# RWKV tiles handed on in two halves of 256 columns, layer norms transposed by row blocks, and new orders for the four engines

## The chip, the cores and the metric

The kernel runs on all 8 NeuronCores of one Trainium2 chip. Each core takes 2 of 16 sequences and runs the same program; nothing is exchanged between cores. The time is device microseconds of the slowest core. In what follows PE is the matmul engine (TensorE) and PEld its weight load, DVE is VectorE, ACT ScalarE, POOL GpSimd and SP the engine that starts the transfers.

## The reference

Input is `x` of 16 sequences, 256 positions, 256 channels, all in float32. Four blocks follow each other, each fed with a layer norm (no gain or offset) of the running `x` and added to it:

```python
x = x + attention(layernorm(x))      # 16 heads of 128, 4 key/value heads, q and k normed, rotary, causal
x = x + ffn(layernorm(x))            # down(silu(gate(x)) * up(x)), hidden 1024
x = x + rwkv(layernorm(x))
x = x + ffn(layernorm(x))            # the same weights again

def rwkv(x):
    h = layer_norm(x, ln1_g, ln1_b); hh = time_shift(h)          # hh: h of the position before
    k, v, r = (mix(h, hh, m) @ W.T for each of Wk, Wv, Wr)       # mix = h * m + hh * (1 - m)
    x = x + (sigmoid(r) * wkv(k, v)) @ Wo.T
    h = layer_norm(x, ln2_g, ln2_b); hh = time_shift(h)
    kv = silu(mix(h, hh, cm_mk) @ Wkey.T) @ Wval.T
    return x + sigmoid(mix(h, hh, cm_mr) @ Wcr.T) * kv
```

## The kernel before

All activations of a core stay on chip: `x` as 128 rows by 4 row blocks (2 sequences of 2 blocks) by 256 columns. A matmul in float32 is made of three passes over a rounded part ("hi") and a rest ("lo"): hi x hi, lo x hi, hi x lo (`products`, L204). So each operand goes through the engines as a pair: ACT rounds it (`..hi` stages), DVE or POOL takes the rest (`..lo` stages), and PE waits for the rest.

The work is cut into stages, named kind.number.part, and each engine runs its own list of them, written out by hand at the top of the file (`TENSOR_ORDER`, `SCALAR_ORDER`, `GPSIMD_ORDER`, `VECTOR_ORDER`). An engine works strictly down its list; a stage waits on semaphores for its inputs and for the buffers it writes. Kinds in `SHARED` may stand in DVE's list or in POOL's. Between neighbouring engines nothing but these waits sets the order.

First comes attention for 8 pairs of head group and sequence (stages `project`, `turnq`, `scores`, `exps`, `turnp`, `sums`, `out`), then the FFN of the two sequences (`fturn`, `up`, `silu`, `gate`, `hhi`, `hlo`, `down`; numbers 0 and 1), then RWKV for sequences 0 and 1, then the FFN again (numbers 2 and 3). The rows of the normed `x` are turned by PE against an identity (`turn`, L565) before each of them: `turnx`, `fturn`, `rturn`.

RWKV of one sequence s, in its order of dependence:

- `fadd.s` adds the FFN's output to `x` (L1115); `rstat.s` takes mean and variance; `rroot` is a power on POOL (L967); `ryhat.s` applies them (`apply`, L1021); `rturn.s.0` on PE; `rshift.s.0` writes `hT` (L893)
- `diff.s.0` (L490) is the difference to the position before; `mix.s.0` to `mix.s.2` (L1144) are the inputs of k, r and v; `mixhi` rounds them (L903), `mixlo` takes the rest (L470)
- `proj.s.0` to `proj.s.2` are k, r and v. `floor.s` (L1152), `wexp.s` (L908, L909), `rtanh.s` (L915), then `gr.s` (L1161), `ge.s` (L1165) and `o.s` (L1172) make the weighted value, `ohat.s` and `orest.s` (L920, L475) split it, `rout.s` multiplies by Wo
- `yadd.s` (L1179) adds it and measures it, `yroot.s` (L971), `yhat.s` (L1021), `rturn.s.1`, `rshift.s.1`, `diff.s.1`, `mix.s.3` and `mix.s.4`, `key.s.0` to `key.s.3`, `val.s.0` to `val.s.3`, `cr.s`, `gain.s`

`proj.s.0`, `proj.s.1` and so on each fill one PSUM bank of 512 columns (5 banks in turn, `take_bank`). All these tiles are 128 partitions by 2 x 256 elements, and every stage handles its tile whole: one wait, then one instruction of 512 columns or two of 256 of which the last signals. `warm.n` stages are n matmuls on zeros into a bank that nobody reads (L771); 49 stand in the first 45 us and 16 in the RWKV stage.

ACT's functions come from tables: it has to load one when it goes from exponentials to SiLU or back. `project.t.u` fills one of two banks, so it waits for `normalise` of two stages before it.

Of the kernel before, what the change touches and what calls it, by code (L numbers as in the profile page):

```python
# [1276 lines left out]
```

## Time and profile before

| | us |
|---|---|
| median of 3 runs | 278.87 |
| lowest, highest | 278.01, 306.63 |
| the profiled execution | 278.27 |
| its slowest core's span (core 2) | 276.5 |
| spans of the 8 cores | 273.8 to 276.5 |

| engine | busy us | share of the span |
|---|---|---|
| PE | 260.4 | 94% |
| DVE | 214.5 | 78% |
| ACT | 180.5 | 65% |
| POOL | 115.8 | 42% |

The profile is of one execution, on its slowest core; times in it count from the span's start. A row of a timeline gives the start, the duration and the instruction, with its line, output and inputs, and in brackets how long the engine had been idle before and what released it. An engine's pipeline overlaps, so a duration is somewhat longer than the distance to the next start.

### The profile page before, as it was taken

To read this page: it belongs to the slowest core of one execution; us is meant where nothing else is said; L and a number is where in the kernel's file an instruction comes from. 1 tells how busy PE (TensorE), PEld (TensorE's weight loads), DVE (VectorE), ACT (ScalarE), POOL (GpSimd) and SP (SyncE) were. 2 spreads that over 40 slices of the span, in tenths; PEclk is the share of its full clock that TensorE was granted. 3 is DMA by queue.
4 is the path that set the end of the run, shared out by engine and by line. 5 is a ranking of instruction groups with operands and counts; after the bars stand their busy time and mean duration, and the time that the engine had idled before them with its cause. 6 is when DMAs were issued, how large, how long until landed. Compare 5 with 4: busy or idle time off the path is not lost.

```text
span 276.5 us, 5495 instructions; the slowest of 8 cores (273.8 to 276.5 us)
## 1 busy us (share of the span) xinstructions
PE 260.4 (94%) x1921; PEld 234.7 (85%) x1921; DVE 214.5 (78%) x442; ACT 180.5 (65%) x593; POOL 115.8 (42%) x119
## 2 busy tenths in 40 slices
...
DMA packets 5290, 13.85 MB, mean 50 GB/s; under 512 B 656, under 2 KB 1936, under 8 KB 5264
## 3 DMA queue, kind: packets, MB, share of 16 engines
...
## 4 chain that ended last, share of the span: by engine, by line
PE 75%; DVE 10%; ACT 7%; issue 3%; DMA 2%; POOL 1%; SPq 0%; ACTq 0%
PE bank L204 63%; PE bank L607 5%; PE bank L634 4%; ACT sq L819 2%; DMA wg_raw<-w_group 2%; ACT qn L840 2%; DVE csum L991 1%; PE bank L565 1%; ACT probs L865 1%; DVE wg_lo L448 1%; DVE probs L1077 1%; PE bank L620 1%; PE bank L771 1%; ACT qT_hi L808 1%; DVE wg_raw L996 1%
## 5 line engine op out<-in xcount | busy, mean ns | idle before, releaser
L204 PE MATMUL bank<-xT_hi,fw_hi 128*128 128x256 f32 x128 | 36.2, 283 | 0.0
L204 PE MATMUL bank<-xT_lo,fw_hi 128*128 128x256 f32 x128 | 35.9, 280 | 0.0
L204 PE MATMUL bank<-xT_hi,fw_lo 128*128 128x256 f32 x128 | 35.9, 280 | 0.0
L865 ACT ACTIVATE probs<-bank,negmax 128x128 f32<-128x128 f32 (+1 forms) x64 | 28.4, 508 | 4.5 <-DVE negmax L1064 4.4
L879 ACT ACTIVATE f_h<-bank 128x256 f32<-128x256 f32 x32 | 12.2, 383 | 26.7 <-PE bank L204 24.3
L958 POOL TENSOR_TENSOR rstd<-ve,half 128x4 f32<-128x4 f32 (+1 forms) x24 | 28.0, 1169 | 1.9
L819 ACT ACTIVATE sq<-bank 128x128 bf16<-128x128 f32 x80 | 23.1, 362 | 7.2 <-PE bank L204 7.2
L1111 DVE TENSOR_TENSOR f_h<-f_h,bank 128x256 f32<-128x256 f32 x32 | 13.3, 417 | 18.4 <-ACT f_h L879 18.4
L204 PE MATMUL bank<-wg_hi,xT_hi 128*128 128x512 f32 (+1 forms) x64 | 23.4, 366 | 3.2 <-DVE xT_lo L1036 2.5
L840 ACT ACTIVATE qn<-bank,rstd 128x128 f32<-128x128 f32 x80 | 25.1, 448 | 0.5 <-DVE v_lo L1044 0.5
L204 PEld LDWEIGHTS bank<-xT_hi,fw_hi 128*128 128x128 f32 x128 | 24.1, 188 | 0.1
L204 PEld LDWEIGHTS bank<-xT_lo,fw_hi 128*128 128x128 f32 x128 | 24.1, 188 | 0.1
L204 PEld LDWEIGHTS bank<-xT_hi,fw_lo 128*128 128x128 f32 x128 | 24.1, 188 | 0.0
L485 POOL TENSOR_TENSOR f_h_lo<-f_h,f_h_hi 128x256 fp32r<-128x256 f32 x10 | 8.9, 891 | 35.0 <-ACT f_h_hi L884 35.0
L204 PE MATMUL bank<-wg_lo,xT_hi 128*128 128x512 f32 (+1 forms) x64 | 22.1, 346 | 0.0
L204 PE MATMUL bank<-wg_hi,xT_lo 128*128 128x512 f32 (+1 forms) x64 | 22.1, 345 | 0.0
L884 ACT CAST f_h_hi<-f_h 128x256 fp32r<-128x256 f32 x32 | 12.9, 405 | 12.7 <-PE bank L204 8.3
L819 ACT ACTIVATION_READ_ACCUMULATOR sq<-bank 128x1 f32 x80 | 20.4, 294 | 0.0
L771 PE MATMUL bank<-idle 128*128 128x512 bf16 x65 | 19.1, 448 | 1.3 <-POOL deps L975 1.3
L204 PE MATMUL bank<-qT_hi 128*128 128x128 f32 (+1 forms) x64 | 20.2, 316 | 0.0
L1036 DVE TENSOR_TENSOR pT_lo<-bank,pT_hi 128x512 fp32r<-128x512 f32 x24 | 16.2, 683 | 4.5 <-ACT pT_hi L808 4.5
L204 PE MATMUL bank<-fw_hi,f_h_hi 128*128 128x256 f32 x64 | 18.3, 286 | 0.3 <-DVE f_h_lo L485 0.3
...
## 6 DMA issues: line engine op xcount, KB each, us to landing
...
```

The lines of the kernel that those rows point to most:

```text
L204: mm = pe.matmul(out, lhs[a], rhs[b], start=first and n == 0, stop=last and n == 2, skip_group_check=True)
L607: return pe.matmul(o, src, ident[:, :], start=clear, stop=False, is_transpose=True, skip_group_check=True)
L634: mm = pe.transpose(bank[:, h * P:(h + 1) * P], src, ident[:, :])
L771: pe.matmul(G[0][:, :] if tail else W[:, :], idle[:, 0:P], idle[:, :], start=True, stop=True, skip_group_check=True)
L819: a = act.activation(sq[:, u, h * D:(h + 1) * D], bank[:, at:at + D], ACT.Square, accum_out=ssum[:, u, h:h + 1])
L840: a = act.activation(qn[:, u, h * D:(h + 1) * D], bank[:, at:at + D], ACT.Copy, scale=rstd[:, u, h:h + 1])
L865: a = act.activation(probs[:, u, h * keys:(h + 1) * keys], bank[:, h * keys:(h + 1) * keys], ACT.Exp, bias=negmax[:, r:r + 1], accum_out=r ...
L879: act.activation(f_h[:, t % 2, :], G[t % 2][:, 0:SEQ], ACT.Silu).then_inc(silu, 1)
L884: act.copy(f_hs[0][:, d % 2, :], f_h[:, d % 2, :]).then_inc(h_hi, 1)
L958: pool.tensor_tensor(rstd[:, u, 0:n], ve[:, u, 0:n], half[:, 0:n], ALU.pow).then_inc(rstd_ready, 1)
L1036: dve.tensor_tensor(lo, turn_bank(use)[:, 0:width], hi.bitcast(F32), ALU.subtract).then_inc(turned_lo[use[0]], 1)
L1111: dve.tensor_tensor(h, h, G[t % 2][:, SEQ:2 * SEQ], ALU.mult).then_inc(h_made, 1)
```

## The change

- `diff`, `mixlo`, `orest`, and on ACT `mixhi`, `ohat`, `rtanh`, and on DVE `gr`, `ge` and `o` now do their tile in two pieces of 256 columns (k = 0 and 1); each piece waits for its own input piece and signals by itself. `rshift` and `mix`, which already were two instructions, signal after each.
- On PE `proj`, `rout`, `key` and `cr` run over k outside and over the output halves inside, and wait for each half of their input before its matmuls. The count of matmuls is the same.
- A layer norm signals after each of its two row blocks, and `turn` goes by row blocks, waiting for each.
- The four orders are new throughout. Transfers are issued as before.

The lists differ in nearly every line; the diff shows those around the stages spoken of here, and the edits of functions in part (the same edit recurs in `o_rest`, `receptance`, `weigh`, `shifted`, `r_tanh`, `o_round`, `mix`, and the other waits follow the new counts).

```diff
@@ -50,7 +50,8 @@
 
 SHARED = ("wglo", "wolo", "fwlo", "rwlo", "mixlo", "orest", "klo", "hlo", "diff", "xyadd", "wgsum", "tables", "first",
           "second", "biased", "rotate")
-STEPS = {"tables": 5}
+STEPS = {"tables": 5, "diff": NK, "mixlo": NK, "orest": NK}
+HALVES = True
 TURN_KINDS = ("turnx", "turnq", "turnp", "sums")
 CONSTS = 2
 U = 3
...
-    warm.11 turnx.0 warm.11 project.0.0 project.0.1 warm.7 turnx.1 project.0.2 project.1.0 warm.9 warm.2
...
-    turnq.7.2 out.5 turnp.6.0 turnp.6.1 scores.7.0 turnp.6.2 scores.7.1 fturn.0 sums.6.0 sums.6.1 up.0.0
-    scores.7.2 up.0.1 out.6 turnp.7.0 turnp.7.1 turnp.7.2 up.0.2 up.0.3 down.0.0 sums.7.0 down.0.1 sums.7.1
...
-    down.1.5 proj.0.0 down.1.6 down.1.7 proj.0.1 proj.0.2 rturn.1.0 warm.4.1 warm.8.1 rout.0 proj.1.0 warm.4.1
-    rturn.0.1 proj.1.1 proj.1.2 key.0.0 key.0.1 key.0.2 rout.1 key.0.3 cr.0 val.0.0 rturn.1.1 val.0.1 val.0.2
...
+    warm.11 turnx.0 warm.2 warm.11 turnx.1 project.0.0 project.0.1 warm.5 warm.9 project.0.2 project.1.0 warm.2
...
+    turnp.6.0 turnp.6.1 scores.7.0 turnp.6.2 fturn.0 scores.7.1 sums.6.0 up.0.0 scores.7.2 up.0.1 sums.6.1
+    up.0.2 turnp.7.0 out.6 down.0.0 turnp.7.1 turnp.7.2 up.0.3 sums.7.0 sums.7.1 down.0.1 up.0.4 out.7 down.0.2
...
+    down.1.6 down.1.7 proj.0.1 proj.0.2 warm.4.1 rturn.1.0 rout.0 warm.8.1 warm.4.1 proj.1.0 rturn.0.1 proj.1.1
+    proj.1.2 key.0.0 key.0.1 key.0.2 rout.1 key.0.3 val.0.0 cr.0 rturn.1.1 val.0.1 val.0.2 val.0.3 key.1.0
...
-    rwhi.0 fxhi.0 ohi.6.0 exps.7.0 ohi.6.1 exps.7.1 exps.7.2 silu.0.0 silu.0.1 hhi.0.0 rwhi.1 phi.7.0 phi.7.1
...
+    silu.0.0 ohi.6.0 exps.7.1 hhi.0.0 ohi.6.1 phi.7.0 exps.7.2 silu.0.1 hhi.0.1 phi.7.1 phi.7.2 rwhi.1 rwhi.2
...
-    lnroot.0 wglo.0.1 lnroot.1 power.0.0 power.0.1 first.0.0 first.0.1 power.0.2 power.1.0 power.1.1 power.1.2
...
+    lnroot.0 lnroot.1 power.0.0 power.0.1 power.0.2 power.1.0 second.1.0 power.1.1 power.1.2 rotate.1.0
...
-    gate.1.7 mixlo.0.1 hlo.1.7 floor.0 mixlo.0.2 fadd.1 rstat.1 gr.0 ryhat.1 ge.0 o.0 diff.1.0 orest.0 mix.1.0
-    mix.1.1 yadd.0 mix.1.2 yhat.0 floor.1 mixlo.1.1 diff.0.1 mix.0.3 ry.1 mixlo.0.3 xyadd.0 gr.1 ge.1 o.1
-    mix.0.4 orest.1 mixlo.0.4 yadd.1 klo.0.0 klo.0.1 yhat.1 klo.0.3 klo.0.2 diff.1.1 mix.1.3 mixlo.1.3 gain.0
-    mix.1.4 fstat.2 mixlo.1.4 fxhat.2 klo.1.0 fxlo.2 gate.2.0 klo.1.1 hlo.2.0 gate.2.1 klo.1.2 gate.2.2 gate.2.3
...
+    mix.0.2 hlo.1.4 mixlo.0.0 hlo.1.5 mixlo.0.2 gate.1.6 ry.0 hlo.1.6 gate.1.7 mixlo.0.1 hlo.1.7 floor.0 fadd.1
+    rstat.1 gr.0 ge.0 ryhat.1 o.0 orest.0 diff.1.0 mix.1.0 yadd.0 mix.1.1 mix.1.2 mixlo.1.1 yhat.0 floor.1
+    mixlo.1.2 diff.0.1 mix.0.3 mixlo.0.3 gr.1 ge.1 mix.0.4 o.1 orest.1 klo.0.0 ry.1 yadd.1 klo.0.1 yhat.1
+    xyadd.0 klo.0.2 klo.0.3 diff.1.1 mix.1.3 mixlo.1.3 gain.0 fstat.2 fxhat.2 klo.1.0 mix.1.4 mixlo.1.4 fxlo.2
+    gate.2.0 xyadd.1 gate.2.1 klo.1.2 hlo.2.1 klo.1.3 gate.2.2 gain.1 gate.2.3 hlo.2.2 fstat.3 gate.2.4 hlo.2.3
...
@@ -337,8 +338,8 @@
             if kind == "fturn":
                 return x_split, n + 1
             if kind == "proj":
-                return rs[n][("floored", "tanh", "o_made")[q]], 1
-            name, count = {"rturn": ("hT_ready", q + 1), "rout": ("y_added", 1), "key": ("s_made", q + 1), "cr": ("tanh", 2),
+                return rs[n][("floored", "tanh", "o_made")[q]], (1, NK, NK)[q]
+            name, count = {"rturn": ("hT_ready", NK * (q + 1)), "rout": ("y_added", 1), "key": ("s_made", q + 1), "cr": ("tanh", NK + 1),
                            "val": ("u_made", 1)}[kind]
             return rs[n][name], count
...
+        def part_of(kind, n, part, k):
+
+            semaphore, count = split(kind, n, part)
+            return semaphore, count - NK + k + 1
         def mix_rest(eng, s, m):
-            eng.wait_ge(rs[s]["mix_hi"], m + 1)
             place = mixs[s][PLACE_MIX[m]]
-            eng.tensor_tensor(place[1][:, :, :], mixf[s][:, SLOT_MIX[m], :, :], place[0][:, :, :].bitcast(F32),
-                              ALU.subtract).then_inc(split("mixlo", s, m)[0], 1)
+            for k in range(NK):
+                eng.wait_ge(rs[s]["mix_hi"], NK * m + k + 1)
+                eng.tensor_tensor(place[1][:, k, :], mixf[s][:, SLOT_MIX[m], k, :], place[0][:, k, :].bitcast(F32),
+                                  ALU.subtract).then_inc(split("mixlo", s, m)[0], 1)
...
         def unshifted(eng, s, c):
-            eng.wait_ge(rs[s]["hT_ready"], c + 1)
-            eng.tensor_tensor(diff[s][:, :, :], hT[s][:, :, 1:SEQ + 1], hT[s][:, :, 0:SEQ],
-                              ALU.subtract).then_inc(split("diff", s, c)[0], 1)
+            for k in range(NK):
+                eng.wait_ge(rs[s]["hT_ready"], NK * c + k + 1)
+                eng.tensor_tensor(diff[s][:, k, :], hT[s][:, k, 1:SEQ + 1], hT[s][:, k, 0:SEQ],
...
-                    turn(xhat[s], take_turn_bank(("turnx", s, 0))).then_inc(turned["turnx"], 1)
-
-                def turn(src, bank):
-                    for k in range(NK):
-                        for b in range(NB):
+                    turn(xhat[s], take_turn_bank(("turnx", s, 0)), ln_x, s).then_inc(turned["turnx"], 1)
+
+                def turn(src, bank, ready, count):
+
+                    for b in range(NB):
+                        pe.wait_ge(ready, NB * count + b + 1)
+                        for k in range(NK):
                             mm = pe.transpose(bank[:, (k * NB + b) * P:(k * NB + b + 1) * P],
                                               src[:, b, k * P:(k + 1) * P], ident[:, :])
                     return mm
...
                 def project_mix(s, m):
-                    pe.wait_ge(*split("mixlo", s, m))
                     pe.wait_ge(*split("rwlo", m // 2))
                     o = take_bank("proj", s, m)
-                    for c in range(NK):
-                        for k in range(NK):
+                    for k in range(NK):
+                        pe.wait_ge(*part_of("mixlo", s, m, k))
+                        for c in range(NK):
                             mm = products(pe, o[:, c * SEQ:(c + 1) * SEQ], [p[:, k, c * P:(c + 1) * P] for p in w_proj[m]],
-                                          [p[:, k, :] for p in mixs[s][m]], k == 0, k == NK - 1)
+                                          [p[:, k, :] for p in mixs[s][m]], k == 0 and c == 0, k == NK - 1)
                     mm.then_inc(rs[s]["proj"], 1)
 
-                def by_rows(o, lhs, rhs):
-                    for b in range(NB):
-                        for k in range(NK):
+                def by_rows(o, lhs, rhs, *ready):
+                    for k in range(NK):
+                        pe.wait_ge(*part_of(*ready, k))
+                        for b in range(NB):
                             mm = products(pe, o[:, b * HID:(b + 1) * HID], [p[:, k, b * P:(b + 1) * P] for p in lhs],
-                                          [p[:, k, :] for p in rhs], k == 0, k == NK - 1)
+                                          [p[:, k, :] for p in rhs], k == 0 and b == 0, k == NK - 1)
                     return mm
...
                 def hi_mix(s, m):
                     r = rs[s]
-                    act.wait_ge(r["mixed"], m + 1)
                     if m > 2:
                         act.wait_ge(r["proj"], m - 2)
-                    act.copy(mixs[s][PLACE_MIX[m]][0][:, :, :], mixf[s][:, SLOT_MIX[m], :, :]).then_inc(r["mix_hi"], 1)
+                    for k in range(NK):
+                        act.wait_ge(r["mixed"], NK * m + k + 1)
...
-                def apply(dst, src, mv, root):
+                def apply(dst, src, mv, root, made):
                     for b in range(NB):
-                        a = dve.tensor_scalar(dst[:, b, :], src(b), mv[:, b, 0:1], root[:, b:b + 1], ALU.subtract, ALU.mult)
-                    return a
+                        dve.tensor_scalar(dst[:, b, :], src(b), mv[:, b, 0:1], root[:, b:b + 1], ALU.subtract,
+                                          ALU.mult).then_inc(made, 1)
 
...
                 def o_in(s, _):
                     r = rs[s]
-                    dve.wait_ge(r["weighed"], 1)
                     dve.wait_ge(r["proj"], 3)
                     dve.wait_ge(*split("mixlo", s, 1))
-                    dve.tensor_tensor(flat(mixf[s][:, SLOT_O, :, :]), bank_of("proj", s, 2)[:, :], flat(ri[s][:, :, :]),
-                                      ALU.mult).then_inc(r["o_made"], 1)
+                    for k in range(NK):
+                        dve.wait_ge(r["weighed"], k + 1)
+                        dve.tensor_tensor(mixf[s][:, SLOT_O, k, :], bank_of("proj", s, 2)[:, k * SEQ:(k + 1) * SEQ],
+                                          ri[s][:, k, :], ALU.mult).then_inc(r["o_made"], 1)
 
                 def add_y(s, _):
```

## Rows read from the trace of the kernel before

**Rows 1.** Busy time by stretch, core 2: us, each engine busy (instructions), TensorE clock, DMA
```profile
20.00:62.00 42.00, 40.76 (x267) 32.84 (x265) 39.46 (x67) 42.00 (x173) 33.84 (x35) 1.00 0.26 85
62.00:189.00 127.00, 126.03 (x976) 118.63 (x975) 110.21 (x212) 93.43 (x324) 61.11 (x56) 1.00 0.12 36
189.00:210.00 21.00, 17.35 (x125) 14.13 (x124) 18.71 (x49) 11.66 (x19) 5.81 (x5) 1.00 0.00 1
210.00:276.50 66.50, 62.88 (x527) 62.35 (x525) 33.84 (x83) 26.61 (x59) 10.99 (x12) 0.99 0.03 9
```

**Rows 2.** Timeline of PE, 196 to 210 us: start, duration, instruction [idle before, releaser]
```profile
196.61 2.75 PE L771 MATMUL bank<-idle 128*128 128x512 bf16 x12
199.28 0.39 PE L204 MATMUL bank<-rw_hi,mix_hi 128*128 128x256 f32 x1
...
202.07 0.39 PE L204 MATMUL bank<-mix_hi,rw_hi 128*128 128x256 f32 x1 [1.14 <-POOL mix_lo L470]
...
206.38 0.39 PE L204 MATMUL bank<-mix_hi,rw_hi 128*128 128x256 f32 x1 [1.02 <-DVE mix_lo L470]
...
209.50 0.39 PE L204 MATMUL bank<-mix_hi,rw_hi 128*128 128x256 f32 x1
```

**Rows 3.** Timeline of DVE, 191 to 204 us
```profile
191.93 0.69 DVE L1115 TENSOR_TENSOR x<-bank,x 128x512 f32<-128x512 f32 x1
...
195.33 0.73 DVE L1021 TENSOR_SCALAR yh<-x,r_mv,r_rstd 128x256 f32<-128x256 f32 x2 [0.59 <-POOL r_rstd L967]
...
197.93 0.69 DVE L490 TENSOR_TENSOR yh<-hT 128x512 f32<-128x512 f32 x1 [0.54 <-ACT hT L893]
198.54 0.69 DVE L475 TENSOR_TENSOR mix_lo<-mixf,mix_hi 128x512 fp32r<-128x512 f32 x1
199.14 1.67 DVE L1144 SCALAR_TENSOR_TENSOR mixf<-yh,cols,hT 128x256 f32<-128x256 f32 x4
200.97 0.69 DVE L1179 SCALAR_TENSOR_TENSOR y<-bank,y 128x512 f32<-128x512 f32 x1 [0.16 <-PE bank L204]
...
203.91 0.73 DVE L1021 TENSOR_SCALAR yh<-y,r_mv,r_rstd 128x256 f32<-128x256 f32 x2 [0.19 <-POOL r_rstd L971]
```

**Rows 4.** Timeline of ACT, 196 to 198 us
```profile
196.88 1.02 ACT L893 ACTIVATE hT<-bank,cols 128x256 f32<-128x256 f32 x2 [2.94 <-PE bank L565]
```

**Rows 5.** Groups by shape, whole span: line, engine, form, count, busy us, mean ns, idle
```profile
L884 ACT CAST f_h_hi<-f_h 128x256 fp32r<-128x256 f32 x32 | 12.9, 405 | 12.7 <-PE bank L204 8.3 <-DVE f_h L1111 4.3
...
L485 DVE TENSOR_TENSOR f_h_lo<-f_h,f_h_hi 128x256 fp32r<-128x256 f32 x22 | 9.2, 420 | 3.3 <-ACT f_h_hi L884 3.3
...
L485 POOL TENSOR_TENSOR f_h_lo<-f_h,f_h_hi 128x256 fp32r<-128x256 f32 x10 | 8.9, 891 | 35.0 <-ACT f_h_hi L884 35.0
...
L903 ACT CAST mix_hi<-mixf 128x512 fp32r<-128x512 f32 x10 | 6.2, 620 | 9.6 <-DVE mixf L1144 9.6
```

**Rows 6.** Cores: span, mean granted TensorE clock
```profile
core 2: 276.5 us, clock 0.986
...
core 6: 275.9 us, clock 1.000
```

**Rows 7.** Busy time from 16 to 17 us, core 2
```profile
16.00:17.00 1.00, 1.00 (x3) 0.81 (x4) 1.00 (x4) 0.35 (x1) 0.38 (x1) 0.50 1.10 193
```

**Rows 8.** Timeline of DVE, 62 to 65 us
```profile
62.64 2.35 DVE L1077 TENSOR_TENSOR probs<-probs,rinv 128x1024 f32<-128x1024 f32 x1
```

**Rows 9.** Timeline of DVE, 139 to 143 us
```profile
139.16 0.69 DVE L1082 TENSOR_TENSOR x<-bank,x 128x512 f32<-128x512 f32 x1
...
141.96 0.74 DVE L1021 TENSOR_SCALAR f_xhat<-x,f_mv,f_rstd 128x256 f32<-128x256 f32 x2 [0.23 <-POOL f_rstd L963]
```

**Rows 10.** Timeline of PE at 142.75 us
```profile
142.75 0.66 PE L565 MATMUL bank<-ident,f_xhat 128*128 128x128 f32 x4
```

**Rows 11.** Timeline of ACT, 149.8 to 152 us: a table load and what follows
```profile
149.85 1.28 ACT L879 ACT_TABLE_LOAD   x1
151.15 0.66 ACT L879 ACTIVATE f_h<-bank 128x256 f32<-128x256 f32 x2
```

More of the change, by code:

```diff
@@ L117 @@
+    down.3.6 down.3.7
 """)
 SCALAR_ORDER = stages_of("""
[L119 to L122 removed]
@@ L152 @@
[L152 to L153 removed]
+    lnroot.0 lnroot.1 power.0.0 power.0.1 power.0.2 power.1.0 second.1.0 power.1.1 power.1.2 rotate.1.0
+    rotate.1.1 power.2.0 power.2.1 rotate.1.2 second.2.1 power.2.2 power.3.0 first.2.2 second.2.2 power.3.1
+    wglo.2.1 second.3.1 power.3.2 second.3.0 first.3.1 power.4.0 first.3.0 rotate.3.2 wglo.3.0 power.4.1
@@ L154 @@
+    power.4.2 second.4.1 power.5.0 first.5.0 power.5.1 power.5.2 first.5.1 second.5.1 rotate.5.0 power.6.0
+    first.5.2 power.6.1 rotate.5.2 second.6.1 power.6.2 power.7.0 rotate.6.1 power.7.1 power.7.2 rotate.7.0
+    first.7.1 second.7.2 rotate.7.1 wolo.3 rotate.7.2 fwlo.2 froot.0 rwlo.0 rwlo.2 froot.1 hlo.0.6 rroot.0.0
+    rroot.0.1 diff.0.0 rroot.1.0 rroot.1.1 mixlo.1.0 yroot.0 mixlo.0.4 yroot.1 froot.2 klo.1.1 hlo.2.0 froot.3
+    hlo.3.3 hlo.3.5
 """)
 VECTOR_ORDER = stages_of("""
-    lnstat.0 wgsum.0.0 lnx.0 wgcen.0.0 lnstat.1 wgcen.0.1 wglo.0.0 wgsum.1.0 wgsum.1.1 xlo.0 wgcen.1.0 scaled
@@ L182 @@
-    hlo.2.2 gate.2.4 gain.1 hlo.2.3 fstat.3 gate.2.5 hlo.2.4 fxhat.3 gate.2.6 fxlo.3 gate.2.7 hlo.2.7 gate.3.0
-    gate.3.1 fadd.2 gate.3.2 gate.3.3 gate.3.4 hlo.3.3 gate.3.5 hlo.3.4 gate.3.6 gate.3.7 hlo.3.6 hlo.3.7 fadd.3
+    lnstat.0 wgsum.0.0 lnx.0 wgcen.0.0 lnstat.1 wgcen.0.1 wglo.0.0 lnx.1 wglo.0.1 xlo.0 wgsum.1.0 scaled
+    wgcen.1.0 tables.0 tables.1 wgsum.1.1 xlo.1 second.0.0 second.0.1 first.0.0 wgcen.1.1 first.0.1 vlo.0
+    rotate.0.0 rotate.0.1 wgsum.2.0 wgcen.2.0 first.0.2 second.0.2 wglo.1.1 rotate.0.2 qlo.0.0 wgsum.2.1 qlo.0.1
@@ new lines @@
+    qlo.5.2 second.6.0 vlo.6 rinv.4.1 norm.4.1 olo.3.1 maxima.5.0 second.6.2 plo.4.0 maxima.5.1 rotate.6.0
+    first.6.1 first.6.2 plo.4.1 plo.4.2 rotate.6.2 maxima.5.2 rinv.5.0 fwlo.4 olo.4.0 second.7.0 olo.4.1
+    rinv.5.1 norm.5.0 add.3 qlo.6.0 first.7.0 norm.5.1 qlo.6.1 qlo.6.2 second.7.1 vlo.7 plo.5.0 plo.5.1 plo.5.2
+    maxima.6.0 first.7.2 maxima.6.1 rinv.6.0 olo.5.0 olo.5.1 maxima.6.2 norm.6.0 qlo.7.0 qlo.7.1 qlo.7.2
+    rinv.6.1 norm.6.1 add.5 fstat.0 plo.6.0 fxhat.0 maxima.7.0 fxlo.0 rinv.7.0 plo.6.1 gate.0.0 plo.6.2
```

198 lines of the change are left out of this document (95 added, 103 removed).

## The prediction

> **What bounds the kernel now.** I read the busy time by stretch first. From 62 us on the matmul engine (PE) is the bound: it is busy for 126.03 of 127 us up to 189, then for 17.35 of 21.00 up to 210, then for 62.88 of 66.50 with the store at the end in it [rows 1]. Before that it is ScalarE (ACT): from 20 to 62 us it is busy 42.00 of 42.00, DVE 39.46 [rows 1]. So the change can win in two places: before 62 us, by what ACT has to do before PE's queue is full, and between 189 and 210, where PE idles 3.65 us and also runs 16 filler matmuls.
>
> The timeline of PE shows that second place. Filler runs at 196.61; `rout.0` starts at 199.28; `proj.1.0` starts at 202.07 after a wait of 1.14 us, `proj.1.1` at 206.38 after 1.02, `key.0.0` at 209.50 [rows 2]. From 209.50 PE has enough queued, so what counts is how early `key.0.0` starts. Behind each start stands a chain from DVE over ACT and back, in tiles of 512 columns [rows 3, 4].
>
> **The change: halves.** No engine's arithmetic grows, PE's count of matmuls is the same and so is the filler (65, of which 16 stand in this stage). Split are 24 tiles per run: 4 differences, 10 rests of mixes, 2 of o, 2 each of gate, weighting and product on DVE or GpSimd (22 tiles), and the tanh of r on ACT (2), besides ACT's 12 roundings. A 256-column piece takes 0.42 us on DVE, 0.41 on ACT, 0.89 on GpSimd; a 512-column rounding 0.62 on ACT [rows 5], a 512-column DVE tile 0.69 [rows 3]. Two pieces of 256 back to back take 0.73 [rows 3], so a split costs DVE from 0.04 (0.73 - 0.69) to 0.15 (2 x 0.42 - 0.69). About nine of them fall between 189 and 210: 0.4 to 1.4 us, against 2.29 us in which DVE idles there (21.00 - 18.71 [rows 1]). I take 0.04 to 0.07 each and count it in the steps below; if that cover is gone it goes onto the path.
>
> **Walk through 191 to 210 us**, on the clock of the trace. `fadd.1` starts at 191.93 [rows 3]; `mixlo.0.2` moves from in front of it, but PE's last down product allows only 0.1 us earlier. The statistics and GpSimd's root are untouched, so `ryhat.1` starts about 195.25 instead of 195.33 [rows 3]. Then, in the new order:
> - `o.0`, rounding, rest: the first half is ready after 195.95 + 0.35 (product) + 0.41 + 0.42 = about 197.2, where the old rest ran from 198.54 to 199.23 behind `diff.1.0` [rows 3]. `rout.0` starts at 197.3, not 199.28: 2.0 us earlier. It ends at 198.7: 12 matmuls take 1.4 us, as the 24 of `proj.1.1` and `proj.1.2` fill the time from 206.38 to 209.50 but for a short gap [rows 2].
> - `hT` now stands behind ACT's rounding of o: first half 197.1 to 197.65, second to 198.1, where both were done at 197.90 [rows 4]. First halves of difference, mix, rounding, rest on GpSimd: 198.1, 198.95, 199.4, 200.35 (0.42, 0.42 after a second difference of 0.42, 0.41, 0.89 [rows 5]). `proj.1.0` could start at 200.35 instead of 202.07. Between it and `rout.0` stand 12 fillers now, 2.75 us by the old 12 [rows 2], so it starts at 201.4 and ends at 202.8. That is harmless: PE's next data come later.
> - `yadd.0` follows `rout.0`: 199.3 instead of 200.97 [rows 3], statistics done at 201.3. But the new order puts `mix.1.1`, `mix.1.2` and `mixlo.1.1` (1.67 for four mix pieces [rows 3], then 0.7) in front of `yhat.0`, so that starts at 203.5, not 203.91 [rows 3]. Its transposes go by row blocks and start after the first piece, at 203.95, and end at 204.6.
> - `proj.1.1` at 204.6 instead of 206.38 [rows 2]: its rest is ready at 203.5. `proj.1.2` ends at 207.4, its rest moved from GpSimd to DVE and done at 205.6.
> - `key.0.0` needs `hT` (205.3), the difference behind DVE's queue (206.0), the mix (206.75), a rounding that waits behind both exponentials on ACT (207.05 to 207.45) and the rest (207.9): PE starts it at 207.95 instead of 209.50, **1.55 us earlier**.
>
> After that my walk finds no wait of PE up to the second FFN: `orest.1` is ready at 211.6 for `rout.1` at 212.2, `klo.0.1` at 216.4 for `val.0.1` at 218.3, `mixlo.1.3` at 221.8 for `key.1.0` at 222.5. `fturn.2` may wait 0.3 and `fturn.3` as much. I take **-1.6 us** for the stage; bounds 0 (DVE is the limit) and -3.65 (all the idle time goes).
>
> **Entry of the first FFN.** `fturn.0` moves in front of `scores.7.1`, which gives it 0.9 us less cover. `add.5` starts at 139.16, `fxhat.0` at 141.96 behind GpSimd's root, and nothing here starts earlier; PE reached the transposes at 142.75, at once with the data [rows 9, 10]. Now it reaches them at 141.8, waits until 142.45 for the first block and ends at 143.05. The old order was past both stages at 143.16, the new one is past both at 143.95, as `scores.7.1` still has to run: **+0.7 us**, from 0 to +1.0.
>
> **Two more table loads.** `silu.0.0` now stands between `exps.7.0` and `exps.7.1`, `silu.0.1` behind `exps.7.2`. The old order had one load here, 1.28 us [rows 11]; the new one has three: 2.56 us more on ACT. Walked through, `exps.7.2` ends at 153.3; `down.0.0`, which waits for it, is due at 154.5, and `norm.7.1` is done at 154.7 for transposes due at 155.2. So the loads are hidden with 0.5 us to spare: 0, and +2.1 (2.56 - 0.5) if they are not.
>
> The row shows the next activation 0.02 us after the load's end (149.85 + 1.28, then 151.15) [rows 11]: no drain. The Trainium skill (ScalarE: Activation LUTs, What ACT_TABLE_LOAD costs) counts 1.28 us for the load and 1.38 for a drain, 2.66 per switch; by that the two extra switches would take 5.3 us of ACT, and the two ahead of `exps.7.2` would be 2.8 us later than I walked, against a margin of 0.5. I go by the row.
>
> **The start.** Two effects. First, on core 2 PE's clock stood at half (0.50) while it made the first projection [rows 7]; PE had idled before it. The new order puts two fillers and the second sequence's transposes in that gap. Core 6 kept the full clock and ended at 275.9 against 276.5 [rows 6], so without the drop the slowest core gains **0.6 us** (0 to 0.6). Second, ACT's queue: up to `exps.1.2`, on which PE's last wait before 189 hangs, the new order leaves out a 512-column and a 256-column copy (0.6 + 0.4, at most 1.0 [rows 5]) and has `wghi.1.0` behind the first square in place of `xhi.1`, 0.2 dearer (768 columns against 512, by the same slope). The norm behind it took 2.35 us [rows 8]. On the other side DVE takes over `first.0.0`, `first.0.1` and `wglo.0.1` from GpSimd, some 2 us, with 2.54 us of idle time (42.00 - 39.46 [rows 1]). I take **-0.4 us**; bounds -1.3 (all of PE's idle time there, 42.00 - 40.76) and +2.0 (all that DVE took over).
>
> **Sum.** -1.6 + 0.7 + 0 - 0.6 - 0.4 = -1.9 us. The profiled execution took 278.27 us (span of its slowest core 276.5, 1.8 around it), so it would be 276.4. The median of the runs is 0.6 above it, 278.87, which gives 277.0.
>
> **Rivals.**
> - *More is won.* The reordering takes PE's waits at 20 to 62 us as well, and the stage gives all its idle time: -3.65 - 1.3 - 0.6 = -5.5, 273.3 us. For it: idle time is there in rows. Against: DVE is busy 18.71 of 21 us. Chance 0.14.
> - *Halves bring nothing.* DVE is the limit between 189 and 210; the splits at 0.15 each and the waits between pieces use up the 2.29 us, and a half only waits in its queue. Then -0.4 - 0.6 + 0.7 + 0.3: 278.9 us. Chance 0.18.
> - *Slower: the table loads land on the path.* They sit ahead of `exps.7.1` and `exps.7.2`; past the margin of 0.5 us each us of delay is one of PE, through `norm.7.1` or `down.0.0`. All of it: +2.1, against -1.9 for the rest: 279.1 us. From a delay of 2.4 us the kernel is slower. Chance 0.12; the page's drain would be this case with 2.3 us: 279.3.
> - *DVE becomes the limit before 62 us.* +2.0 in place of -0.4: 279.4 us. Chance 0.10.
>
> The forecast has 0.46. The range, 8 in 10, is 274.0 to 280.3: it takes in the three rivals around no change and part of the first. About 2% is what a measurement of this kernel can tell from none, 5.6 us: faster by more only at the end of the first rival, 0.08; slower by more only if both last ones come together and grow, 0.03; within, 0.89.
>
> **What would show it.** Right: `rout.0`'s matmuls 1.5 to 2 us earlier against the end of `proj.0.2`, `key.0.0` about 1.5 us earlier against it, a wait of about 0.6 us at `fturn.0`, three table loads between 143 and 155 us with no wait of PE behind them, clock at 1.0 in the first projection. Wrong: a new wait on `probs` near 155, DVE without idle time in the RWKV stage and mixes queued behind each other, or waits of PE between 62 and 189 where there were none, as I walked that stretch only at its end.

## The result and the profile after

The median went from 278.01 to 276.41 us over 7 runs each; the ratio of the times is 0.9952, with a 95% interval of 0.994 to 0.9963. One of the seven runs before, at 306.63 us, was in a slower state of the chip, and the ratio is of the runs outside it. The profiled execution took 276.86 us, its slowest core spans 274.5 (276.5 before), and DVE and ACT are each busy some 4.5 us longer, POOL 16 us shorter, PE 1.7 shorter.

| | before, us busy | after, us busy |
|---|---|---|
| PE | 260.4 | 258.7 |
| DVE | 214.5 | 219.1 |
| ACT | 180.5 | 185.0 |
| POOL | 115.8 | 99.7 |

The same stretches as [rows 1], core 2 after the change:

```profile
20.00:62.00 42.00, 38.76 (x255) 31.78 (x255) 39.88 (x68) 41.14 (x169) 29.51 (x31) 1.00 0.26 85
62.00:189.00 127.00, 125.82 (x974) 118.73 (x974) 111.61 (x218) 96.48 (x324) 54.88 (x55) 1.00 0.13 37
189.00:210.00 21.00, 18.44 (x137) 15.72 (x137) 19.69 (x62) 13.15 (x27) 3.89 (x5) 1.00 0.01 2
210.00:274.50 64.50, 60.40 (x507) 59.83 (x505) 34.77 (x89) 25.53 (x61) 7.42 (x9) 1.00 0.03 9
```

PE is still the bound from 62 us on (125.82 of 127 us). In the RWKV stage it idles 2.56 us, where it idled 3.65. Its timeline there, against [rows 2]:

```profile
195.06 0.67 PE L575 MATMUL bank<-ident,yh 128*128 128x128 f32 x4 [0.18 <-DVE yh L1034]
196.67 0.36 PE L205 MATMUL bank<-rw_hi,mix_hi 128*128 128x256 f32 x1 [0.94 <-DVE mix_lo L483]
...
198.17 2.76 PE L780 MATMUL bank<-idle 128*128 128x512 bf16 x12
200.58 0.47 PE L205 MATMUL bank<-mix_hi,rw_hi 128*128 128x256 f32 x1
...
203.14 0.67 PE L575 MATMUL bank<-ident,yh 128*128 128x128 f32 x4 [0.80 <-DVE yh L1034]
203.57 0.36 PE L205 MATMUL bank<-mix_hi,rw_hi 128*128 128x256 f32 x1
...
207.21 0.36 PE L205 MATMUL bank<-mix_hi,rw_hi 128*128 128x256 f32 x1 [0.57 <-DVE mix_lo L477]
```

`rout.0` starts at 196.67 (199.28 before), `proj.1.0` at 200.58 right behind the filler, with its data ready (202.07, after a wait of 1.14), `key.0.0` at 207.21 (209.50). DVE behind it, against [rows 3]:

```profile
191.22 0.69 DVE L1128 TENSOR_TENSOR x<-bank,x 128x512 f32<-128x512 f32 x1 [0.42 <-PE bank L205]
...
194.51 0.73 DVE L1034 TENSOR_SCALAR yh<-x,r_mv,r_rstd 128x256 f32<-128x256 f32 x2
195.16 0.75 DVE L1189 TENSOR_TENSOR mixf<-bank,ri 128x256 f32<-128x256 f32 x2
196.10 0.76 DVE L483 TENSOR_TENSOR mix_lo<-mixf,mix_hi 128x256 fp32r<-128x256 f32 x2 [0.19 <-ACT mix_hi L933]
196.87 0.88 DVE L499 TENSOR_TENSOR yh<-hT 128x256 f32<-128x256 f32 x2
197.67 0.88 DVE L1157 SCALAR_TENSOR_TENSOR mixf<-yh,cols,hT 128x256 f32<-128x256 f32 x2
198.46 0.68 DVE L1196 SCALAR_TENSOR_TENSOR y<-bank,y 128x512 f32<-128x512 f32 x1
...
202.59 0.73 DVE L1034 TENSOR_SCALAR yh<-y,r_mv,r_rstd 128x256 f32<-128x256 f32 x2
```

The rest of o now runs at 196.10 in two pieces, ahead of `diff.1.0` at 196.87. Before it stood behind it.

The start of a core's work varies: `turnp.6.0` starts between 136.25 and 138.96 us on the eight cores before. So I cut the span at three points of PE's timeline that have the same work ahead of them in each kernel, and take the mean of the 8 cores. The two middle columns agree on all cores of these two kernels to 0.1 us; the first does not.

| kernel | `turnp.6.0` starts | to `proj.0.0` | from there to `key.0.0` | from there to the end | sum |
|---|---|---|---|---|---|
| before | 137.55 | 49.95 | 20.63 | 67.03 | 275.16 |
| after | 137.02 | 50.66 | 19.03 | 66.93 | 273.64 |
| difference | -0.53 | +0.71 | -1.60 | -0.10 | -1.52 |

So in this pair of executions the attention gains half a microsecond, the entry of the FFN loses 0.7, and the RWKV stage gains 1.7.

### The profile page after: what moved, and what is told of

Same layout as the page of the kernel before. It is cut to its first block, busy times and chain, and to the rows that moved or that the text cites. A ratio compares the mean times of both kernels' runs of the same rounds, so it can differ in the third digit from the quotient of the medians.

```text
span 274.5 us, 5530 instructions; the slowest of 8 cores (272.6 to 274.5 us)
## 1 busy us (share of the span) xinstructions
PE 258.7 (94%) x1918; PEld 233.2 (85%) x1921; DVE 219.1 (80%) x471; ACT 185.0 (67%) x609; POOL 99.7 (36%) x112
## 4 chain that ended last, share of the span: by engine, by line
PE 64%; ACT 12%; DVE 6%; DMA 5%; issue 4%; POOL 4%; SPq 3%; ACTq 0%; DVEq 0%; POOLq 0%
PE bank L205 56%; DMA fw_raw<-w_ffn 5%; PE bank L617 3%; ACT sq L828 3%; ACT qn L849 2%; PE bank L644 2%; ACT probs L874 2%; PE bank L575 1%; ACT fw_hi L808 1%; SPq L522 1%; POOL m L428 1%; ACT qT_hi L817 1%; POOL m L414 1%; POOL ve L969 1%; DVE mixf L1157 1%
## 5 line engine op out<-in xcount | busy, mean ns | idle before, releaser
L874 ACT ACTIVATE probs<-bank,negmax 128x128 f32<-128x128 f32 (+1 forms) x64 | 27.3, 474 | 1.7 <-DVE negmax L1077 1.1
L849 ACT ACTIVATE qn<-bank,rstd 128x128 f32<-128x128 f32 x80 | 24.2, 415 | 3.1 <-POOL rstd L971 3.0
L971 POOL TENSOR_TENSOR rstd<-ve,half 128x4 f32<-128x4 f32 (+1 forms) x24 | 25.1, 1046 | 1.9
L828 ACT ACTIVATE sq<-bank 128x128 bf16<-128x128 f32 x80 | 22.3, 338 | 3.3 <-PE bank L205 3.3
L969 POOL TENSOR_TENSOR ve<-ssum,deps 128x4 f32<-128x4 f32 (+1 forms) x24 | 8.6, 359 | 30.2 <-ACT sq L828 30.2
L828 ACT ACTIVATION_READ_ACCUMULATOR sq<-bank 128x1 f32 x80 | 19.4, 269 | 0.0
L205 PE MATMUL bank<-wo_hi,oT_hi 128*128 128x256 f32 x64 | 18.3, 286 | 0.0
```

Source lines behind the costliest of these rows:

```text
L205: mm = pe.matmul(out, lhs[a], rhs[b], start=first and n == 0, stop=last and n == 2, skip_group_check=True)
L828: a = act.activation(sq[:, u, h * D:(h + 1) * D], bank[:, at:at + D], ACT.Square, accum_out=ssum[:, u, h:h + 1])
L849: a = act.activation(qn[:, u, h * D:(h + 1) * D], bank[:, at:at + D], ACT.Copy, scale=rstd[:, u, h:h + 1])
L874: a = act.activation(probs[:, u, h * keys:(h + 1) * keys], bank[:, h * keys:(h + 1) * keys], ACT.Exp, bias=negmax[:, r:r + 1], accum_out=r ...
L969: pool.tensor_tensor(ve[:, u, 0:n], ssum[:, u, 0:n], deps[:, 0:n], ALU.add).then_inc(var_ready, 1)
L971: pool.tensor_tensor(rstd[:, u, 0:n], ve[:, u, 0:n], half[:, 0:n], ALU.pow).then_inc(rstd_ready, 1)
```

## The experiments

Each ratio is against the kernel before on the same chip; below 1 is faster. "The pieces" are the edits of functions (256 columns, row blocks, PE's loops), "the orders" the four lists. The lists can be cut at two places where both kernels have the same stages behind them on all engines: at the entry of the first FFN (`fxhat.0`), and where sequence 0 enters RWKV (`fadd.0`).

**Pieces alone.** The changed kernel with the four lists of before:

```diff
-    warm.11 turnx.0 warm.2 warm.11 turnx.1 project.0.0 project.0.1 warm.5 warm.9 project.0.2 project.1.0 warm.2
+    warm.11 turnx.0 warm.11 project.0.0 project.0.1 warm.7 turnx.1 project.0.2 project.1.0 warm.9 warm.2
...
```

> The changed code (pieces of 256 columns, row blocks) with the four orders of before. If pieces and order each do part of the gain in the RWKV stage (my theory), the pieces alone shorten the chain of yadd, norm, hT, difference, mix, rounding and rest by about 0.3 us at each of some three links that have nothing queued ahead: -0.8 us against before (0.997), with rout.0 hardly earlier, since its rest still stands behind diff.1.0. If the order does it all, 0 to +0.3 us (1.000 to 1.001). If the pieces do it all, -1.6 us (0.994).

**Orders alone.** The changed kernel with the functions of before:

```diff
-            for k in range(NK):
-                eng.wait_ge(rs[s]["mix_hi"], NK * m + k + 1)
+            eng.wait_ge(rs[s]["mix_hi"], m + 1)
...
```

> The code of before (whole tiles of 512 columns) with the four orders of the change. My theory: the attention orders give about -1.0 us, the FFN entry costs +0.5, and the RWKV order gives some -0.8 by itself (o.0 and its rest ahead of diff.1.0): -1.3 us against before (0.995). If the pieces do all the work of the RWKV stage: -0.5 us (0.998).

**Both, from RWKV on only.** The changed kernel with the lists of before ahead of the second cut, here DVE's list at that place:

```diff
-gate.0.7 rwlo.5 hlo.0.7 gate.1.0 rwlo.4 hlo.1.0
+gate.0.7 hlo.0.6 rwlo.5 gate.1.0 rwlo.0 hlo.1.0
 fadd.0 gate.1.1 rstat.0 gate.1.2 hlo.1.1 ryhat.0
```

> The changed code; the orders of before up to the point where sequence 0 enters RWKV, those of the change from there on. My theory: -1.6 us against before (0.994), which is the RWKV stage alone, as forecast, without the gain at the start and the loss at the FFN entry. Rival, that the gain came from the attention part: under -0.5 us (over 0.998).

**The attention's orders only.** The kernel before with the lists of the change ahead of the first cut:

```diff
-    warm.11 turnx.0 warm.11 project.0.0 project.0.1 warm.7 turnx.1 project.0.2 project.1.0 warm.9 warm.2
+    warm.11 turnx.0 warm.2 warm.11 turnx.1 project.0.0 project.0.1 warm.5 warm.9 project.0.2 project.1.0 warm.2
...
 turnp.6.2 scores.7.1 fturn.0 sums.6.0 sums.6.1 up.0.0
```

> The code of before; the orders of the change up to the first FFN's entry, those of before from there on. My theory: turnp.6.0 comes 1.4 us earlier on the cores where DVE's norm at 62 us took 2.33 us beside GpSimd, and about the same as before on the two cores where it took 1.21; the slowest core gains 1.0 to 1.4 us (0.996). The norm takes 1.22 us on all cores. Rival, that what is won at the start is lost again before the entry: 0 us (1.000).

| kernel | ratio, 95% interval | `turnp.6.0` | to `proj.0.0` | to `key.0.0` | to the end |
|---|---|---|---|---|---|
| pieces alone | 1.0022 (1.001 to 1.0033) | 137.82 | 49.93 | 20.87 | 66.87 |
| orders alone | 1.0036 (1.0022 to 1.0051) | 136.60 | 50.89 | 20.99 | 67.58 |
| both, RWKV only | 0.9943 (0.9928 to 0.9957) | 137.55 | 50.02 | 18.81 | 66.93 |
| attention's orders | 0.9971 (0.9959 to 0.9983) | 136.98 | 50.00 | 20.62 | 67.26 |

Pieces alone were forecast at -0.8 us and lost 0.6; orders alone at -1.3 and lost 1.0; together in the RWKV stage they gain the 1.6 of the forecast. Of the 1.0 that the orders alone lose, the entry of the FFN has 0.9 and the start gives 1.0 back; the RWKV stage has 0.4 up to `key.0.0` and 0.6 behind it. In that stage the two edits need each other. With the old orders `rout.0` comes only 0.9 us earlier behind `proj.0.0` (9.50 against 10.40), since the rest of o still queues. With the new orders and whole tiles it comes 1.1 earlier (9.31), but `yhat.0` now queues behind four mix instructions and a whole rest, PE waits 1.15 us for it and 1.30 more at `key.0.0`, which comes 0.2 us later than before on the cores that kept the clock (20.80 to 20.89).

That is not all for the pieces alone. From `proj.0.0` to `key.0.0` its cores fall into two sorts: 20.03 to 20.14 on four, 21.63 to 21.67 on the four others. The stretch by microseconds on core 2, one of the latter:

```profile
205.00:206.00 1.00, 1.00 (x8) 1.00 (x8) 1.00 (x4) 1.00 (x3) 0.00 (x0) 0.70 0.00 0
206.00:207.00 1.00, 1.00 (x7) 1.00 (x7) 1.00 (x4) 0.89 (x3) 0.00 (x0) 0.50 0.03 8
207.00:208.00 1.00, 1.00 (x6) 1.00 (x6) 1.00 (x4) 0.78 (x3) 0.00 (x0) 0.50 0.04 8
208.00:209.00 1.00, 1.00 (x8) 1.00 (x7) 1.00 (x4) 1.00 (x1) 0.00 (x0) 0.59 0.00 0
```

The third number from the end is the granted clock: half, 1.2 GHz, from 205.4 to 208.8 us, with PE busy all the time. What PE did before, on the same core:

```profile
200.57 1.04 PE L778 MATMUL bank<-idle 128*128 128x512 bf16 x4
202.94 0.41 PE L573 MATMUL bank<-ident,yh 128*128 128x128 f32 x2 [1.33 <-DVE yh L1032]
203.58 0.44 PE L573 MATMUL bank<-ident,yh 128*128 128x128 f32 x2 [0.23 <-DVE yh L1032]
204.79 0.35 PE L203 MATMUL bank<-mix_hi,rw_hi 128*128 128x256 f32 x1 [0.77 <-DVE mix_lo L475]
```

It had idled 1.33, 0.23 and 0.77 us in the gaps before these rows. The gaps are the same on all eight cores (1.30 to 1.33 at the first), and the clock fell on four of them. So the next run fills the first gap.

**Pieces alone, with five fillers more.** PE's list:

```diff
-proj.1.0 warm.4.1 rturn.0.1
+proj.1.0 warm.9.1 rturn.0.1
```

> The pieces with the orders of before, which took 1.002 of before, plus five filler matmuls ahead of rturn.0.1, where PE idled 1.33 us. In that kernel four cores showed the granted clock at 0.50 for some 3.4 us from 205 us on and ended 1.5 us later than the four without. If the idle time brought the clock down: no core shows it at half there, key.0.0 comes 20.0 to 20.1 us behind proj.0.0 on every core, and the kernel gains 0.85 us on before (0.997). If the clock fell for another reason: as without the filler, 1.002.

Ratio 0.9975 (0.9962 to 0.9989). No core drops its clock there, and `key.0.0` comes at 20.04 to 20.15 on all eight. Core 2:

```profile
206.00:207.00 1.00, 1.00 (x11) 1.00 (x10) 1.00 (x4) 1.00 (x5) 0.00 (x0) 1.00 0.06 16
207.00:208.00 1.00, 1.00 (x11) 1.00 (x10) 1.00 (x3) 0.98 (x2) 0.00 (x0) 1.00 0.00 0
```

Five matmuls on zeros are worth 1.3 us of the slowest core (0.0047 of 278), which is the pieces' loss turned into a gain of 0.7. The gain of the pieces alone, without the clock, is 0.5 us up to `key.0.0` (20.63 to 20.13). The orders alone show the same drop on two cores (1 and 6), from 197 to 201 us, behind waits of 0.57 and 1.32 us; core 6 was the slowest at 277.0.

**The changed kernel with the old entry of the FFN.** The lists of before between the two cuts, here PE's and ACT's:

```diff
-fturn.0 scores.7.1 sums.6.0 up.0.0 scores.7.2 up.0.1 sums.6.1 up.0.2 turnp.7.0 out.6
+scores.7.1 fturn.0 sums.6.0 sums.6.1 up.0.0 scores.7.2 up.0.1 out.6 turnp.7.0
...
-exps.7.0 silu.0.0 ohi.6.0 exps.7.1 hhi.0.0 ohi.6.1 phi.7.0 exps.7.2 silu.0.1
+ohi.6.0 exps.7.0 ohi.6.1 exps.7.1 exps.7.2 silu.0.0 silu.0.1 hhi.0.0
```

> The changed kernel, but between the first FFN's entry (fxhat.0) and sequence 0's entry into RWKV the four engines keep the order of before. The RWKV part alone gave -1.6 us, the attention orders alone -0.8, all together -1.3. If the parts add up, the FFN entry cost +1.0 us and this kernel gains -2.4 us against before (0.9915). If instead the attention part's gain is lost to something later than the entry, this kernel is like the changed one: -1.3 us (0.995).

**`fturn.0` put back.** The changed kernel, PE's list:

```diff
-turnp.6.2 fturn.0 scores.7.1 sums.6.0
+turnp.6.2 scores.7.1 fturn.0 sums.6.0
```

> The changed kernel with fturn.0 behind scores.7.1 on PE again, nothing else. If the wait of 0.55 us at fturn.0 is the entry's cost: -0.5 us against the changed kernel (0.993 to before), no wait at fturn.0. If the cost is one of ACT's two added table loads or of the new order around them: no change against the changed kernel (0.995).

**SiLU's first stage behind the exponentials.** The changed kernel, ACT's list, and DVE's:

```diff
-exps.7.0 silu.0.0 ohi.6.0 exps.7.1 hhi.0.0 ohi.6.1 phi.7.0 exps.7.2 silu.0.1
+exps.7.0 ohi.6.0 exps.7.1 ohi.6.1 exps.7.2 silu.0.0 silu.0.1 hhi.0.0 phi.7.0
...
-plo.6.1 gate.0.0 plo.6.2 maxima.7.1 norm.7.0 maxima.7.2 olo.6.0 hlo.0.0 olo.6.1 plo.7.0 rinv.7.1 norm.7.1
+plo.6.1 plo.6.2 maxima.7.1 norm.7.0 maxima.7.2 olo.6.0 olo.6.1 rinv.7.1 norm.7.1 gate.0.0 hlo.0.0
```

> The changed kernel with silu.0.0, hhi.0.0 and phi.7.0 behind exps.7.2 on ACT and gate.0.0, hlo.0.0 and plo.7.0 behind norm.7.1 on DVE: one table load near 150 us in place of three, 2.56 us less of ACT. If the loads are hidden, as forecast: 0 against the changed kernel (0.995 to before), PE's times at fturn.1 the same within 0.1 us. If they land on the path: -0.3 to -1.0 us.

**No table to load for `silu.0.0`.** The changed kernel with a square in place of that SiLU, so that its output is not the reference's and only its time counts:

```diff
-G[t % 2][:, 0:SEQ], ACT.Silu)
+G[t % 2][:, 0:SEQ], ACT.Square if (n, t) == (0, 0) else ACT.Silu)
```

> The changed kernel, but silu.0.0 takes ACT's square in place of SiLU (the output is not the reference's; the square needs no table but the one loaded for the exponentials). The two added loads at 143.8 and 145.9 us, 2.56 us of ACT, are gone with nothing else moved. If they are hidden, as forecast: 0 to -0.1 us against the changed kernel (0.995 to before). If they are what the FFN entry costs: -0.5 to -1.1 us against the changed kernel (0.991 to 0.9935).

**More cover for the turned x.** The changed kernel, PE's list and DVE's:

```diff
-fturn.0 scores.7.1 sums.6.0 up.0.0 scores.7.2 up.0.1 sums.6.1
+scores.7.1 fturn.0 sums.6.0 sums.6.1 up.0.0 scores.7.2 up.0.1
...
-plo.6.1 gate.0.0 plo.6.2 maxima.7.1
+plo.6.1 plo.6.2 gate.0.0 maxima.7.1
```

> The changed kernel with fturn.0 behind scores.7.1 and sums.6.1 ahead of up.0.0 on PE, and plo.6.2 ahead of gate.0.0 on DVE. With fturn.0 alone put back, the wait of 0.55 us at fturn.0 became one of 0.7 us at up.0.0 for the rest of the turned x. If the entry costs what PE's cover for the chain norm, turn, rounding, rest is short of: neither wait is left, -0.5 to -0.7 us against the changed kernel (0.993). If the cost lies elsewhere in the new order of the entry (ACT's loads): within 0.2 us of the changed kernel (0.995).

| kernel | ratio, 95% interval | `turnp.6.0` | to `proj.0.0` | to `key.0.0` |
|---|---|---|---|---|
| after | 0.9952 (0.994 to 0.9963) | 137.02 | 50.66 | 19.03 |
| old entry | 0.9911 (0.9894 to 0.9929) | 136.73 | 50.03 | 18.81 |
| `fturn.0` back | 0.9946 (0.9932 to 0.996) | 136.73 | 50.70 | 19.03 |
| SiLU behind exponentials | 1.0171 (1.0151 to 1.0192) | 136.90 | 56.90 | 18.81 |
| no table for `silu.0.0` | 0.9939 (0.992 to 0.9958) | 136.82 | 50.66 | 18.81 |
| more cover | 1.0125 (1.0101 to 1.0148) | 137.19 | 54.79 | 19.03 |

The parts add up: -1.6 and -0.8 us for RWKV and attention, and -2.5 for the kernel that has both and not the new entry. The new entry costs 0.63 us up to `proj.0.0` (50.66 - 50.03). PE's timeline in the changed kernel shows the wait, and it is the only gap of PE over 0.04 us between `turnp.6.0` and `proj.0.0`, on all eight cores; with the old entry there is none. In the one with `fturn.0` put back the wait has only moved down the chain, from the normed x to its rest, at `up.0.0`:

```profile
141.06 0.67 PE L575 MATMUL bank<-ident,f_xhat 128*128 128x128 f32 x4 [0.55 <-DVE f_xhat L1034]
```

```profile
142.74 0.39 PE L204 MATMUL bank<-xT_hi,fw_hi 128*128 128x256 f32 x1 [0.70 <-DVE xT_lo L1117]
```

The two other edits made waits of their own. With SiLU behind the exponentials, PE stands 3.90 us at `up.0.2`, whose bank `gate.0.0` frees only after ACT's table load, and the clock was at 0.96 over the 46 us behind 143; the lists of PE and ACT belong together, and this run says nothing of what the loads cost. With `sums.6.1` moved up, PE waits 2.8 us for `plo.6.2`, which stands behind `rinv.7.0` in DVE's list, and five cores then ran at half clock for 3 to 7 us. So the 0.63 us is the chain from the norm over the turned x to its rest, for which PE has too little other work in the new order; no run found an order other than the old one that covers it.

The loads themselves are settled by the run that needs none for `silu.0.0`. Up to `proj.0.0` it takes 50.66 us, as the changed kernel: they are hidden there. But `key.0.0` comes 0.22 us earlier. ACT's timelines show where, the changed kernel first:

```profile
205.38 0.72 ACT L919 ACTIVATE ri<-th,bottom 128x512 f32<-128x512 f32 x1
206.20 0.71 ACT L913 CAST mix_hi<-mixf 128x256 fp32r<-128x256 f32 x2
206.82 0.65 ACT L926 ACTIVATE th<-bank 128x256 f32<-128x256 f32 x2
```

```profile
205.33 0.72 ACT L919 ACTIVATE ri<-th,bottom 128x512 f32<-128x512 f32 x1
205.95 0.70 ACT L913 CAST mix_hi<-mixf 128x256 fp32r<-128x256 f32 x2
206.55 0.66 ACT L926 ACTIVATE th<-bank 128x256 f32<-128x256 f32 x2
```

From the second exponential to the rounding of `mix.0.3` pass 0.82 us against 0.62, 60 us behind the added loads. The `key.0.0` at 19.03 stands in all three kernels of the last table with three loads between 142 and 155 us, the 18.81 in all three with one. The runs show the place and the price (0.22 us), not by what a load does this; the ratios of the two kernels (0.9952 and 0.9939) are too close to tell apart.

**GpSimd's second tile out of the way of DVE's norm.** The kernel with both from RWKV on, GpSimd's list:

```diff
-first.3.0 first.3.1 power.4.0 rotate.3.0
+first.3.1 power.4.0 first.3.0 rotate.3.0
```

> The code with pieces, the orders of before up to RWKV and of the change from there (which gave -1.6 us), with one more edit: on GpSimd first.3.0 stands behind power.4.0, so that GpSimd has one tile of 512 in place of two when DVE's norm of 1024 columns starts near 61 us. If that norm takes 2.33 us because the second tile holds the port that both engines use: it takes 1.22 us on all cores, PE's wait on probs (1.2 us) goes, and the slowest core gains 0.5 to 1.1 us more (0.990 to 0.9925 to before). If the norm is long for another reason: it stays at 2.33 us on most cores, and the time at 0.994.

Ratio 0.9924 (0.9906 to 0.9942), against 0.9943 without that edit: about half a microsecond, though the two intervals overlap. The trace is clearer on the norm: it takes 1.21 or 1.22 us on all eight cores, and PE's wait of 0.97 us on `probs` there is gone. In the kernel before it took 2.33 to 2.36 us on six cores and 1.21 on two. Who pays is seen on core 1 of the kernel before, DVE and then GpSimd, beside [rows 8]; the third row is GpSimd on core 2, the core of [rows 8]:

```profile
61.07 1.21 DVE L1077 TENSOR_TENSOR probs<-probs,rinv 128x1024 f32<-128x1024 f32 x1
```

```profile
59.82 3.61 POOL L413 TENSOR_TENSOR m<-qn,tabA 128x512 f32<-128x512 f32 x2
```

```profile
61.38 2.52 POOL L413 TENSOR_TENSOR m<-qn,tabA 128x512 f32<-128x512 f32 x2
```

GpSimd's two products take 3.61 us where DVE's norm takes 1.21, and 2.52 where it takes 2.35: one of the two stands for 1.1 us. On both cores the norm and GpSimd's second product start together (61.07 and 61.05 on core 1, 62.64 and 62.63 on core 2), so that it is a tie, and goes either way. The Trainium skill (SBUF — State Buffer, Who interferes with whom) says that a DVE instruction with two SBUF inputs contends with a GpSimd instruction that reads SBUF, and that the shared pair of ports is an exclusive lock; the rows agree.

But the edit moves the clash more than it removes it. The product of GpSimd that it puts back now meets a product of DVE that had none beside it. Core 0, DVE and GpSimd with the edit, then DVE without it:

```profile
64.17 1.78 DVE L441 TENSOR_TENSOR m<-m 128x512 f32<-128x512 f32 x1
```

```profile
63.89 1.52 POOL L412 TENSOR_TENSOR m<-qn,tabA 128x512 f32<-128x512 f32 x1
```

```profile
65.81 0.68 DVE L441 TENSOR_TENSOR m<-m 128x512 f32<-128x512 f32 x1
```

It is 1.78 or 1.79 us on all eight cores, 0.68 on all eight without the edit, and PE waits 0.43 us anew near 73 us. From `project.4.0` (58 us) to `out.0` PE takes 5.1 us on every core, as on the two cores where the norm had been short; the other six took 6.2. From `out.0` to `turnp.6.0` it takes 73.94 us in place of 73.08. So a core with the long norm gains some 0.3 us and one with the short norm loses some 0.85; in the mean over the cores the two cancel. The rest of the half microsecond is not shown to be the port's: in the profiled execution without the edit two cores ran at half clock behind 16 us, and with it none.

**`yhat.0` ahead of `mixlo.1.1`.** The changed kernel with the old entry, DVE's list:

```diff
-yadd.0 mix.1.1 mix.1.2 mixlo.1.1 yhat.0 floor.1
+yadd.0 mix.1.1 mix.1.2 yhat.0 mixlo.1.1 floor.1
```

> The changed kernel with the order of before at the FFN entry (which took 0.991 of before), and yhat.0 ahead of mixlo.1.1 on DVE. There PE waited 0.9 us at rturn.0.1 for yhat.0, and 0.35 us at key.0.0. If DVE's order there is what is late: rturn.0.1 comes 0.6 us earlier, key.0.0 0.2 to 0.35 us earlier (18.5 us behind proj.0.0), the kernel -0.3 us (0.990). If DVE's work as a whole sets key.0.0: rturn.0.1 earlier, proj.1.1 waits instead, key.0.0 and the end unchanged (0.991).

Ratio 0.9907 (0.9885 to 0.9929): no different from the 0.9911 without it. `rturn.0.1` comes 0.66 us earlier (14.29 behind `proj.0.0`, not 14.95), `key.0.0` 0.06 (18.75): the wait moved to `key.0.0`, where PE now stands 0.7 us in place of 0.3. DVE's work as a whole sets it: on core 2, DVE has no gap over 0.04 us from 12.15 us behind `proj.0.0` to the end of `mix.0.3` at 18.05, in either order. These two kernels beat both the kernel before and the changed one.

## Why the prediction was right, and where a step was off

The forecast was 277.0 us with a range of 274.0 to 280.3, and no change that can be told; the median is 276.41. The likeliest case is the one that came: -1.9 us forecast from the profiled execution, -1.4 measured between the profiled executions, -1.6 between the medians. The 277.0 stood on a median of 278.87 over three runs, which is 278.01 over seven; from there the forecast would have been 276.1, on the other side of what was measured. The interval (0.994 to 0.9963) tells the gain from none, although it lies inside the 2% of the forecast.

- **Halves and the walk through 191 to 210 us: right.** `key.0.0` was put 1.55 us earlier, and is 1.60 earlier (luck in part: in the kernels without the two added table loads it is 1.82 earlier, and their gap of 0.22 us was not forecast); `rout.0` 2.0, measured 1.91 (10.40 - 8.49); `proj.1.0` held by filler alone, as walked. A split costs DVE 0.06 or 0.07 us where nothing is waited for (0.75 or 0.76 for a pair, 0.69 whole), as forecast. The rival *Halves bring nothing* falls for the pair of edits. The pieces with the old orders did lose time, but not as that rival has it, by DVE: they gained 0.5 us up to `key.0.0` where the clock stayed up. My walk followed data only; that a split without its order lets PE idle, and that the clock pays, was in none of my cases.
- **Entry of the first FFN: right in size.** +0.7 forecast, +0.71 measured, of which 0.63 comes with the order of the entry; the other 0.07 stands also in the kernel with both from RWKV on only (50.02 against 49.95), and not in the pieces alone (49.93). The wait at `fturn.0` is 0.55 us (forecast 0.65). Putting it back alone does not win it again: the next link is as late.
- **Table loads: right at their place, missed elsewhere.** All three are there, PE has no wait behind them. The Trainium skill (ScalarE: Activation LUTs, What ACT_TABLE_LOAD costs) counts a drain of 1.38 us beside each load; here none shows:

```profile
143.78 1.28 ACT L888 ACT_TABLE_LOAD   x1
145.07 0.39 ACT L888 ACTIVATE f_h<-bank 128x256 f32<-128x256 f32 x1
...
145.95 1.28 ACT L874 ACT_TABLE_LOAD   x1
147.25 0.47 ACT L874 ACTIVATE probs<-bank,negmax 128x256 f32<-128x256 f32 x1
```

  The next activation starts 0.01 to 0.02 us after a load's end, as in [rows 11]. The term 0 should have been +0.2: the gap on ACT before `key.0.0`. The rival *Slower: the table loads land on the path* falls.
- **The start: the step that was off.** I had -0.6 for the clock and -0.4 for ACT's queue. Measured is -0.53 as the mean over the cores in this pair. Over the nine kernels with the new start `turnp.6.0` starts at 136.50 to 137.19, mean 136.83; over the four with the old one, without the port's edit, at 137.55 to 137.82, mean 137.64: -0.8. The clock term holds: the clock was at half in or behind the first projection (after 16 us) on 7 of the 40 cores of the five kernels with the old start, and on none of 72 with the new one; in three of the four kernels that had it, such a core was the slowest. These seven cores reach `project.4.0` at 59.25 us in the mean, the 33 others at 58.34. The second term named the wrong cause. I took the norm of 2.35 us [rows 8] as what it costs; half of it was waiting for GpSimd's port, and it is 1.22 or 1.23 on all cores after. Against that stands a new wait of PE in a stretch where I said that one would show me wrong:

```profile
72.37 0.44 PE L617 MATMUL bank<-ident,tabC 128*128 128x128 f32 x2 [0.63 <-DVE oT_lo L1049]
```

  It is 0.63 us, in place of 0.97 on `probs` before. Cut at the same stages for the four kernels with the old start and the nine with the new, the -0.8 is -0.2 up to `project.4.0` (58.57 to 58.36: the clock), -1.0 from there to `out.0` (5.99 to 4.96: the norm) and +0.4 from there to `turnp.6.0` (73.08 to 73.51: the new wait). So the forecast of -1.0 for the start came near by luck, as one of its two causes was wrong.
- *DVE becomes the limit before 62 us* falls: DVE is busy 39.88 of 42 us there (39.46 before). *More is won*, at -5.5 us, falls too: even with the old entry the kernel gains 2.5 us, and the changed one still idles PE for 2.56 of the 3.65 us of the RWKV stage.
